# Scores of a 16-head attention on TensorE: pairs of heads a pair ahead of the maximum, instead of four heads at once

**Profiler page.** One profiled execution on the slowest core, in us unless ns is written; L12 is line 12 of the kernel. 1 busy time (PEld: TensorE's weight loads), 2 busy tenths in 40 slices (PEclk: granted clock), 3 DMA queues, 4 the chain that ended last, 5 costly groups with the idle time before them and its releaser, 6 DMA issues. The chain is left out here.

```text
span 2028.6 us, 29682 instructions
## 1 busy us (share of the span) xinstructions
PE 1818.5 (90%) x10637; PEld 1274.4 (63%) x10644; DVE 1228.1 (61%) x2690; ACT 827.8 (41%) x1739; POOL 235.7 (12%) x270
## 2 busy tenths in 40 slices
PE   5899999999999999995688883689999999998999
PEld 3566656866875884883355552546757667576776
DVE  4433357657657657666767776876575665755343
ACT  2222254345336336334666664544343343532222
POOL 1111121003003003002100002810000000000111
PEclk9899999999999999997899997989999999999999
DMA  6300020000000000002100003030000000000000
GB/s 242 147 1 0 1 74 1 1 11 1 1 1 11 1 1 1 1 1 93 74 2 12 1 2 156 1 121 1 1 11 1 11 1 1 0 1 1 1 1 21
DMA packets 11984, 51.39 MB, mean 25 GB/s; under 512 B 1856, under 2 KB 3136, under 8 KB 9280
## 3 DMA queue, kind: packets, MB, share of 16 engines
q1 hardware_dynamic: 11840, 49.49, 6.4%
HBM read 48.44 MB, written 1.05 MB: 24 GB/s over the span
## 5 line engine op out<-in xcount | busy, mean ns | idle before, releaser
L686 ACT ACTIVATE l1x_probs<-l1x_ps_s,l1x_small 128x640 f32<-128x640 f32 (+1 forms) x128 | 120.0, 938 | 282.2 <-DVE l1x_small L536 282.2
L534 DVE TENSOR_REDUCE l1x_small<-l1x_ps_s 128x1 f32<-128x640 f32 (+1 forms) x128 | 114.0, 891 | 110.5 <-PE l1x_ps_s L767 110.5
L790 PE MATMUL l1x_ps_o<-l1x_v,l1x_probsT 128*128 128x128 f32 x1408 | 178.0, 275 | 0.0
L686 ACT ACTIVATE l3x_probs<-l3x_masked,l3x_small 128x512 f32<-128x512 f32 x128 | 92.4, 722 | 199.1 <-DVE l3x_small L541 199.1
L790 PEld LDWEIGHTS l1x_ps_o<-l1x_v,l1x_probsT 128*128 128x128 f32 x1408 | 167.5, 192 | 1.4 <-issue 1.4
L541 DVE CUSTOM_DVE_ANT_0 l3x_masked<-l3x_ps_s,weights 128x512 f32<-128x512 f32 x128 | 88.2, 691 | 80.0 <-PE l3x_ps_s L764 80.0
L790 PE MATMUL l3x_ps_o<-l3x_v,l3x_probsT 128*128 128x128 f32 x1024 | 136.0, 276 | 0.0
L764 PE MATMUL l1x_ps_s<-l1x_kT,l1x_qT 128*128 128x512 f32 x256 | 133.8, 605 | 0.0
L764 PE MATMUL l3x_ps_s<-l3x_kT,l3x_qT 128*128 128x512 f32 x256 | 131.9, 597 | 0.0
L1143 PE MATMUL l0f_ps_u<-weights,l0f_xnT 128*128 128x512 f32 (+1 forms) x320 | 126.5, 539 | 0.0
L790 PEld LDWEIGHTS l3x_ps_o<-l3x_v,l3x_probsT 128*128 128x128 f32 x1024 | 124.5, 192 | 1.5 <-issue 1.4
(11 more groups left out here) (406 smaller groups left out, 3649.7 us busy)
## 6 DMA issues: line engine op xcount, KB each, us to landing
weights<-in_ctxT SPq DMA_DIRECT2D x10, 512.0 KB, 4.0
weights<-in_l0f_d SPq DMA_DIRECT2D x1, 2176.0 KB, 23.4
weights<-in_l0f_g SPq DMA_DIRECT2D x1, 2112.0 KB, 15.4
weights<-in_l0f_u SPq DMA_DIRECT2D x1, 2112.0 KB, 19.8
l0x_ctxT<-in_ctxT SPq DMA_DIRECT2D x4, 512.0 KB, 9.1
l0x_ctx<-in_ctx SPq DMA_DIRECT2D x4, 512.0 KB, 9.8
weights<-in_l1x_wq SPq DMA_DIRECT2D x1, 2048.0 KB, 11.4
weights<-in_l1x_wo SPq DMA_DIRECT2D x1, 2048.0 KB, 15.8
```

The costliest lines, as they stand in the source:

```text
L534: c = link(nc.vector.tensor_reduce(negmax[:, u:u + 1], ps_s[:, u % 2, 0:keys(j)], AX_X, ALU.max, negate=True))
L686: nc.scalar.activation(probs[:, u % 2, 0:keys(j)], src, ACT.Exp, bias=negmax[:, u:u + 1], scale=query_rs(u) if rope else -1.0, accum_out=r ...
L790: last = nc.tensor.matmul(ps_o[:, h, :], probsT[:, u % 2, k, :], v[:, k, g * HD:(g + 1) * HD], start=(k == 0), stop=(k == n - 1))
```

**Old kernel.**

| What | Value |
|---|---|
| profiled execution, its own time | 2030.79 us |
| its span | 2028.6 us, granted clock 0.966 |
| scores of this attention, first and last start | 1017.2 us and 1222.2 us |
| TensorE busy in 1017 to 1230 us | 175.15 us of 213 |
| VectorE busy in the same stretch | 160.30 us |
| ScalarE busy in the same stretch | 135.47 us |
| one `maximum` on VectorE (128 x 512) | 687 ns |
| `maximum` waiting for scores | 28.2 us in 20 waits |
| `scores` waiting for a maximum | 3.2 us in 5 waits |

**Reference program.**

```python
def _w8a8_linear(x, w, b):              # x and w rounded to int8 levels by row
    qx, sx = _dyn_quant(x)
    qw, sw = _quant_weight(w)
    y = jnp.einsum('bnc,oc->bno', qx, qw) * (sx * sw[:, 0])
    return y + b
B, N, C = x.shape                       # 4, 256, 256
q = _w8a8_linear(x, wq, bq).reshape(B, N, H, D).transpose(0, 2, 1, 3)      # H 16, D 16
k = (cond @ wk.T + bk).reshape(B, L, H, D).transpose(0, 2, 1, 3)           # L 512
v = (cond @ wv.T + bv).reshape(B, L, H, D).transpose(0, 2, 1, 3)
scores = jnp.einsum('bhnd,bhld->bhnl', q, k) * inv_sqrt_d + mask[:, None]
attn = jax.nn.softmax(scores, axis=-1)
o = jnp.einsum('bhnl,bhld->bhnd', attn, v)
return _w8a8_linear(o.transpose(0, 2, 1, 3).reshape(B, N, C), wo, bo)
```

**Modification.**

`scores(n)` now forms two heads, units 2n and 2n + 1, instead of four. It is issued at every odd step s, for units s + 3 and s + 4, and waits for the maximum of unit s, whose pair of banks it reuses. The waits on `scores_ready` count pairs. Two tasks of the next batch's projections stand one step earlier.

```diff
@@ misc_steps
-                                (18, "v", 0), (22, "turn", 0), (28, "turn", 1), (30, "v", 1)):
+                                (18, "v", 0), (22, "turn", 0), (27, "turn", 1), (29, "v", 1)):
@@ maximum
-                dve.wait_ge(scores_ready, u // HG + 1)
+                dve.wait_ge(scores_ready, u // 2 + 1)
@@ take_keys and take_turn
-                    act.wait_ge(scores_ready, TB * NG * (b - 1))
+                    act.wait_ge(scores_ready, 2 * TB * NG * (b - 1))
@@ scores
-                b, j, g, _ = unit(n * HG)
+                b, j, g, _ = unit(2 * n)
                 pe.wait_ge(k_taken, NK * (b + 1))
                 pe.wait_ge(turn_taken, TB * (b + 1))
-                if n:
-                    pe.wait_ge(max_ready, n * HG)
-                for i in range(HG):
+                if n >= 2:
+                    pe.wait_ge(max_ready, 2 * (n - 1))
+                for i in (2 * n % HG, 2 * n % HG + 1):
                     at = slice(i * ROW, (i + 1) * ROW)
                     last = nc.tensor.matmul(ps_s[:, i], qT[at, b % 2, j, g, :], kT[at, b % 2, g % NK, :], start=True, stop=True)
                 last.then_inc(scores_ready, 1)
@@ the tensor program
             scores(0)
+            scores(1)
...
             for s in range(UT + 12):
-                if s % HG == HG - 1 and s + 1 < UT:
-                    scores((s + 1) // HG)
+                if s % 2 and s + 3 < UT:
+                    scores((s + 3) // 2)
                 if 1 <= s <= UT:
                     transpose_probs(s - 1)
```

**Predicted.** No engine was taken as full; pairs add some 34 us of TensorE time but remove its waits. Gains of 3.5 us (last batch) and 0 to 1 us (each other batch) made 4 to 5 us: 2027 us, 8 in 10 within 2015 to 2041.

**Effect.** The kernel needs nearly the same time, 0.45% more.

The changed kernel takes 2040.41 us (median of 5 runs, 2039.2 to 2041.76) against 2031.39 us: 1.0045 times the time before, 95% interval 1.003 to 1.0059. It is 9 us slower.

The account below looks back on a forecast made before the run.

Parts of the forecast that it names:

- The price of a pair: TensorE's scores: two heads take as long as four, 1.07 us more per group, some 34 us over 32 groups.
- The gain of a group without a task: TensorE's scores, transposes and values in such a group: 5.39 us before, 5.15 us after, about 0.25 us gained.
- 0.15 us for VectorE: Added to a group's 5.00 us, because copy-out and two maxima on VectorE take about 2.1 us.
- groups behind an output task: Groups where the wait reaches 2 us: each gains over 1 us, as scores run a pair ahead.
- The ends of batches: First three batches: added scores paid in full where key tasks fill gaps; nothing to 1 us gained per batch.
- The last batch: Groups without a task and groups behind an output task together gain about 3.5 us there.
- The strongest way to the other side: TensorE becomes the limit, only 20 of 34 us come back: about 2045 us; slower by over 0.2% had chance 0.25.

**Why the prediction was wrong.**

The prediction was 2027 us, faster; the kernel took 2040.41 us. A group below is four heads: the time from its weighted values to the next group's. The stage is the time from the first weighted values of the attention to the last, 203.28 us before and 212.62 us after.

- **The price of a pair was right.** It was forecast that two heads take TensorE as long as four, because each head has rows of its own and they run side by side. Measured: 1.06 us for two, 1.07 us for four, and 33 us more busy time in the stage (207.83 for 175.15 us). The Trainium skill, "TensorEngine Tiling (Array Packing)", Key Properties, says that different tiles can load weights and multiply in parallel; the trace agrees.
- **The gain of a group without a task came out, with luck in one term.** 5.15 us was forecast, 5.17 us measured, against 5.39 us before. The forecast added 0.15 us for VectorE, whose 2.1 us it called hardly less than TensorE's 2.0 us, though it is more. No wait for VectorE shows in this group. The 0.15 us are in the transposes: they take 1.03 us to the next start when scores or weighted values follow, not the 0.93 us of the forecast, which was read where a key task follows; 2 x 1.06, 2 x 1.03 and 1.00 give 5.18 us. The Trainium skill, "TensorEngine Tiling (Array Packing)", Key Properties, says that a change of tiling mode drains the array; the trace fits that, with about 0.1 us, but no run isolated it.
- **The step that failed: groups behind an output task.** They were to gain over 1 us each, since the wait there was the longest (up to 2.3 us before). The prediction took the order of TensorE's work for the cause of that wait. But VectorE held it: the output addition is 2.0 us of VectorE work in one piece ahead of the maxima, and scores one pair ahead still need those maxima. In mid batch such groups therefore take as long as before (13.43 for 13.35 us with the following group, clock set aside), with TensorE idle for 1.4 to 1.9 us. With the addition cut into four parts the kernel before already loses most of what was above its usual wait: its longest wait for the copy-out falls from 2.3 to 1.1 us.
- **The ends of batches were put too low.** Key tasks fill the gaps there, and the prediction said that the added scores are paid in full, but set each of the first three batches at nothing to 1 us gained. Measured, two groups at the end of a batch lose 2.5 us (16.78 for 14.25 us), twice, and 1.1 us once, 6.2 us in all. So these three batches lost 0.6 to 2.1 us each, with the clock set aside. The first pair of a batch also waits there, 2.07 us, for the turned queries, which ScalarE copies out behind an exponential that waits for the same maxima. But the kernel before waits too at that place, 1.60 us for a copy-out, and with the addition in four parts, where none of TensorE's waits there is over 0.7 us, pairs still lose 5.8 us at the ends of batches. So these 6 us are mostly the price of pairs, where nothing is left to fill.
- **The term that was missing: the clock.** The prediction had none. Behind the gaps in mid batch the granted clock fell to half, 1.2 GHz, for 3.4 us in two places and 10.2 us in a third; before the change there were two falls of 3.4 us. Against equal groups at full clock this costs 7.9 us after and 2.8 us before. With useless matmuls in just these gaps, the three places ran at full clock and took 7.9 us less. Two new falls elsewhere took back 4.6 us, so the stage was 3.3 us and the total 2.6 us shorter (2037.79 us). The Trainium skill, "TensorE: Matmul & The Clock Gate", What's actually happening, says that the gate follows how busy the array has been recently; the trace agrees.
- **The sum.** Of 9.3 us in the stage, 5.1 us are the clock, 6.2 us the ends of batches, and -2.0 us the rest. The last batch, forecast to gain 3.5 us, lost 1.7 us, of which 1.6 us are the clock.

The main cause of the measured loss is VectorE's output addition in mid batch, which the pairs don't overlap and behind which TensorE idles and loses its clock. With that addition cut into four parts between the maxima, the kernel with pairs took 2023.34 us and the kernel with four heads at once 2022.47 us: 17 us and 8.6 us less, and the loss shrank from 9 us to 0.9 us. Of the 8.3 us between the two gains in the stage, about 6 us are falls of the clock (5.1 us against the pairs with the addition in one piece, 0.9 us in their favour with it in parts) and the rest, 2.3 us, agrees with the waits of TensorE's scores and transposes: they fall by 9.6 us with pairs (14.5 to 4.9 us) and by 7.1 us with four heads (37.2 to 30.1 us). What is left is the price of pairs: about 2 us more than they win, with the clock set aside. It is 5.8 us lost at the ends of batches less some 4 us won in the other groups.

The strongest way to the other side was told in the prediction with 2045 us: TensorE becomes the limit, and new small waits at the output tasks appear. Its sign and size were about right. Its reason was half right: TensorE was the limit at the ends of batches, but in mid batch it waited, and the falls of the clock, which made mid batch slower, were not in it. With each pair cut to half its keys, 27 us less TensorE work saved only 8 us; there too the clock fell more often. The tasks moved by one step are not to blame: put back, the kernel took 2045.1 us.

**What to carry to other kernels.**

Before issuing work further ahead, look at what ends the longest waits. If it is another engine's long piece of in-order work, running ahead doesn't shorten it; cutting that piece up does (here 8.6 us in the old order and 17 us in the new). Splitting matmuls that run side by side on the array costs the full time of each part (here 1.06 us for two heads, 1.07 us for four), so sum that price over the groups whose gaps are already filled. And price a gap in a nearly full TensorE with the chance of a clock fall behind it (here up to 4.8 us for one gap of 1.89 us).

**What the runs showed of the hardware.**

- The clock fell behind gaps of 1.4 to 2.7 us in a TensorE that was otherwise nearly full, and once, with four heads at once and the output addition in parts, behind gaps of 1.00 and 0.63 us close together.
- The length of a gap alone did not decide. In the changed kernel the gap of 1.89 us was followed by half clock for 10.2 us at one place and for 3.4 us at another, and the three gaps of 2.07 us at the ends of batches by none. With one of the tasks moved (the second turn of the queries four steps earlier) the gap of 1.89 us was at one place followed by none.
- Useless matmuls of 1.5 us, in a gap that then ended at the same time, made that group and the next up to 4.8 us shorter.
- With 27 us less to do in the stage TensorE was granted 0.93 on average, against 0.95 in the changed kernel and 0.99 with the output addition in parts.
- The profile named a maximum as what released the first scores of a batch. The maximum that the program waits for had ended 1.2 us earlier; the last of its waits to be met was that on ScalarE's copy of the queries, which ended 0.1 us before the scores began.
